# Softmax product moved from VectorE to GpSimd, layer-norm normalisation from GpSimd to ScalarE

**Trace summary.** How to read it: one execution, slowest core, us unless ns; L and a number is a source line. 1 busy time by engine, 2 the same in 40 slices (tenths; PEclk the granted TensorE clock), 3 DMA queues, 4 the chain that set the end, 5 groups by cost and what they waited for, 6 DMA issues and landing times.

```text
span 356.8 us, 8176 instructions
## 1 busy us (share of the span) xinstructions
PE 293.2 (82%) x2890; PEld 194.3 (54%) x2890; DVE 293.7 (82%) x657; ACT 193.4 (54%) x468; POOL 211.2 (59%) x303
## 2 busy tenths in 40 slices
PE   8258397799979999999888899888989888787860
PEld 5257275576647667666555566555545555444330
DVE  3527469499979999999999999998989999989751
ACT  3603165376657666666666666554646665455540
POOL 6303334467767788866666666665655666444475
PEclk9957689899999999999999999998989999989995
DMA  7584747435672453346343344444443444320000
GB/s 278 141 231 130 212 150 243 135 110 131 174 222 82 129 163 108 103 119 162 104 110 99 107 110 109 119 124 126 116 122 101 121 123 113 101 65 17 20 15 29
DMA packets 34554, 44.40 MB, mean 124 GB/s; under 512 B 11856, under 2 KB 28240, under 8 KB 31696
## 3 DMA queue, kind: packets, MB, share of 16 engines
q1 hardware_dynamic: 33952, 43.27, 42.7%
q10 hardware_dynamic: 560, 0.59, 0.5%
HBM read 33.10 MB, written 9.96 MB: 121 GB/s over the span
## 4 chain that ended last, share of the span: by engine, by line
DVE 49%; PE 24%; DMA 11%; issue 10%; SPq 2%; POOL 2%; ACT 1%; POOLq 0%; DVEq 0%; ACTq 0%
DVE row_max L434 23%; PE misc_bank L644 7%; DVE attn L465 6%; DMA q_stack<-max_parts 6%; PE s_bank L548 5%; DVE o_sb L454 5%; PE oT_bank L628 5%; PE t_bank L568 4%; DMA q_scratch<-q_parts 4%; DVE z L478 3%; DVE attnT L471 3%; DVE max_parts L442 2%; DVE recip L460 2%; DVE misc_bank L443 2%; PE qkv_bank L594 1%
## 5 line engine op out<-in xcount | busy, mean ns | idle before, releaser
L347 ACT ACTIVATE probs<-t_bank 128x512 f32<-128x512 f32 x256 | 148.9, 602 | 108.2 <-PE t_bank L568 108.0
L434 DVE TENSOR_REDUCE row_max<-s_bank 128x4 f32<-128x512 f32 x256 | 170.4, 675 | 36.3 <-PE s_bank L548 35.2
L548 PE MATMUL s_bank<-k_stack,q_stack 72*128 72x128 bf16 x1024 | 102.9, 226 | 11.2 <-DMA k_stack<-k_scratch 9.0
L568 PE MATMUL t_bank<-q_stack,k_stack 75*128 75x512 bf16 x256 | 99.7, 393 | 13.6 <-DMA q_stack<-max_parts 12.2
L548 PEld LDWEIGHTS s_bank<-k_stack,q_stack 72*128 72x128 bf16 x1024 | 75.8, 101 | 58.4 <-issue 25.2
L304 POOL TENSOR_TENSOR rstd<-var_eps,minus_half 128x1 f32<-128x1 f32 x32 | 18.0, 563 | 89.2 <-DVE var_eps L486 89.2
L644 PE MATMUL misc_bank<-wo_sb,attnT 128*128 128x256 f32 x128 | 36.9, 412 | 26.4 <-DVE attnT L471 26.3
L187 POOL TENSOR_TENSOR q_rest<-qT,q_parts 128x256 f32<-128x256 f32 x30 | 24.1, 805 | 40.4 <-ACT q_parts L356 40.4
L644 PEld LDWEIGHTS misc_bank<-wo_sb,attnT 128*128 128x128 f32 x128 | 22.2, 192 | 38.1 <-DVE attnT L471 35.9
L356 ACT ACTIVATE qT<-qkv_bank,bq_scaled 128x128 f32<-128x128 f32 x60 | 22.3, 372 | 35.8 <-PE qkv_bank L604 29.7
L306 POOL TENSOR_SCALAR normed<-z,mean_var,rstd 128x256 f32<-128x256 f32 x32 | 39.3, 1228 | 3.3
(11 more groups left out here) (75 smaller groups left out, 348.2 us busy)
## 6 DMA issues: line engine op xcount, KB each, us to landing
q_stack<-q_scratch SPq DMA_DIRECT2D x32, 576.0 KB
q_scratch<-q_parts SPq DMA_DIRECT2D x32, 192.0 KB, 6.3
k_stack<-k_scratch SPq DMA_DIRECT2D x32, 144.0 KB
in_sb<-inputs SPq DMA_DIRECT2D x3, 1024.0 KB, 7.3
x_sb<-x SPq DMA_DIRECT2D x4, 512.0 KB, 5.9
result<-y SPq DMA_DIRECT2D x16, 128.0 KB, 2.1
k_scratch<-k_parts SPq DMA_DIRECT2D x48, 32.0 KB, 3.7
mask_sb<-mask SPq DMA_DIRECT2D x1, 1024.0 KB, 7.0
```

The lines of the kernel that those rows point to most:

```text
L347: nc.scalar.activation(probs[:, u % 2, kv], t_bank[kv % 2][:], ACT.Exp).then_inc(exp_done, 1)
L434: nc.vector.tensor_reduce(row_max[:, u % 2, GROUP * kv:GROUP * (kv + 1)], s_bank[(KV * u + kv) % S_BANKS][:].rearrange("p (g s) -> p g s", ...
L548: mm = nc.tensor.matmul(to[:, g * S:(g + 1) * S], q_stack[0:TERM_ROWS, slot, GROUP * kv + g], k_stack[0:TERM_ROWS, slot, kv], start=(g == ...
L568: mm = nc.tensor.matmul(t_bank[kv % 2][:], k_stack[0:STACK_ROWS, slot, kv], q_stack[0:STACK_ROWS, slot, GROUP * kv:GROUP * (kv + 1)], star ...
```

**Starting point.**

| | before |
|---|---|
| time, median of 3 runs | 358.5 us (357.04 to 364.07) |
| the profiled execution's own time | 358.59 us |
| its span | 356.8 us |
| PE busy | 293.2 us (82%) |
| VectorE (DVE) busy | 293.7 us (82%) |
| ScalarE (ACT) busy | 193.4 us (54%) |
| GpSimd (POOL) busy | 211.2 us (59%) |

**Computes.**

```python
# B, L, S = 16, 128, 128; H = 256; NH = 32 heads; KVH = 8; HD = 8; EPS = 1e-6
q = hidden_state @ Wq + bq
k = encoder_hidden_state @ Wk + bk
v = encoder_hidden_state @ Wv + bv
...
scores = jnp.einsum('bkgld,bksd->bkgls', q, k) * scale
scores = scores + encoder_attention_mask[:, :, None, :, :]
attn = jax.nn.softmax(scores, axis=-1)
out = jnp.einsum('bkgls,bksd->bkgld', attn, v)
out = out.transpose(0, 3, 1, 2, 4).reshape(b, l, H)
out = out @ Wo + bo
x = out + hidden_state
mu = jnp.mean(x, axis=-1, keepdims=True)
var = jnp.var(x, axis=-1, keepdims=True)
return (x - mu) * jax.lax.rsqrt(var + EPS) * gamma + beta
```

**Patch.** VectorE no longer multiplies by the reciprocals; GpSimd does, and signals `attn_ready`. GpSimd's layer norm is cut in two: `deviation` makes 1/std and a shift of one column, -mean times 1/std, and `affine` applies gamma and beta. Between them GpSimd runs the product of the next unit. The normalisation over 256 columns becomes one ScalarE activation with that scale and shift (`norm`), between `max_first` and the third exponential of the phase.

```diff
--- before.py
+++ after.py
@@ -32,7 +32,7 @@
 X_GROUP = 4
 S_BANKS = 3
 INPUT_GROUPS = ((0, 1), (1, 2), (2, 4), (4, 8), (8, 12), (12, 16))
-MAXT_STEPS, FLIP_STEPS, NORM_STEPS, LN_STEPS = 3, 4, 4, 4
+MAXT_STEPS, FLIP_STEPS, NORM_STEPS, LN_STEPS = 3, 3, 4, 4
 STACK_DMAS = 2
 LEAD = KT * D
 VW = 4 * HD
@@ -112,6 +112,7 @@
         var_eps = sb("var_eps", [P, 1], F32)
         minus_half = sb("minus_half", [P, 1], F32)
         rstd = sb("rstd", [P, 1], F32)
+        shift = sb("shift", [P, 1], F32)
         normed = sb("normed", [P, D], F32)
         scaled = sb("scaled", [P, D], F32)
         y = sb("y", [P, 2, D], F32)
@@ -175,10 +176,12 @@
         exp_done = sem("exp_done")
         oT_ready = sem("oT_ready")
         flip_step = sem("flip_step")
+        attn_ready = sem("attn_ready")
         proj_ready = sem("proj_ready")
         x_bo_ready = sem("x_bo_ready")
         norm_step = sem("norm_step")
         ln_step = sem("ln_step")
+        normed_ready = sem("normed_ready")
         yT_ready = sem("yT_ready")
         yT_copied = sem("yT_copied")
 
@@ -295,17 +298,28 @@
             pool.wait_ge(v_later_padded, 1)
             nc.gpsimd.memset(blocks_of(v_later)[:, :, :, 3 * HD:4 * HD], 1.0).then_inc(v_later_padded, 1)
 
-            def layer_norm(u):
-                layer, b = place(u)
+            def deviation(u):
                 if u == 0:
                     pool.wait_ge(consts_set, 1)
                 done = LN_STEPS * u
                 pool.wait_ge(norm_step, NORM_STEPS * (u + 1))
+                need(pool, normed_ready, u)
                 nc.gpsimd.tensor_tensor(rstd[:], var_eps[:], minus_half[:], ALU.pow).then_inc(ln_step, 1)
                 pool.wait_ge(ln_step, done + 1)
-                nc.gpsimd.tensor_scalar(normed[:], z[:], mean_var[:, 0:1], rstd[:, 0:1],
-                                        ALU.subtract, ALU.mult).then_inc(ln_step, 1)
-                pool.wait_ge(ln_step, done + 2)
+                nc.gpsimd.tensor_scalar(shift[:], mean_var[:, 0:1], rstd[:, 0:1], -1.0,
+                                        ALU.mult, ALU.mult).then_inc(ln_step, 1)
+
+            def normalise(u):
+                pool.wait_ge(flip_step, FLIP_STEPS * u + 2)
+                need(pool, flip_step, FLIP_STEPS * u)
+                o = o_sb[:].rearrange("p (n c) -> p n c", c=2 * HD)
+                nc.gpsimd.tensor_tensor(attn[:].rearrange("p (n d) -> p n d", d=HD), o[:, :, 0:HD],
+                                        recip[:].unsqueeze(2).broadcast_to([P, HEADS, HD]), ALU.mult).then_inc(attn_ready, 1)
+
+            def affine(u):
+                layer, b = place(u)
+                done = LN_STEPS * u
+                pool.wait_ge(normed_ready, u + 1)
                 nc.gpsimd.tensor_tensor(scaled[:], normed[:], rows_sb[:, layer, D:2 * D], ALU.mult).then_inc(ln_step, 1)
                 if layer == 1:
                     need(pool, y_left[u % 2], 16 * ((u - BATCH) // 2))
@@ -326,7 +340,11 @@
 
             for t in range(-AHEAD, UNITS + 5):
                 if live(t - 4):
-                    layer_norm(t - 4)
+                    deviation(t - 4)
+                if live(t - 3):
+                    normalise(t - 3)
+                if live(t - 4):
+                    affine(t - 4)
                 if live(t - 3):
                     add_bo(t - 3)
                 if 2 <= t + AHEAD < UNITS:
@@ -371,6 +389,12 @@
                 need(act, max_rows_loaded[u % 2], 16 * (u // 2))
                 nc.scalar.activation(max_parts[0:HEADS, u % 2], maxT_ps, ACT.Copy).then_inc(max_high, 1)
 
+            def norm(u):
+
+                act.wait_ge(ln_step, LN_STEPS * u + 2)
+                nc.scalar.activation(normed[:], z[:], ACT.Identity, bias=shift[:, 0:1],
+                                     scale=rstd[:, 0:1]).then_inc(normed_ready, 1)
+
             def copy_yT(b):
                 act.wait_ge(yT_ready, b + 1)
                 nc.scalar.activation(in_sb[:, b, 0].rearrange("p k l -> p (k l)"), qkv_bank[:, 0:KT * L],
@@ -394,6 +418,8 @@
                 exp(g + 1)
                 if live(t - 1):
                     max_first(t - 1)
+                if live(t - 4):
+                    norm(t - 4)
                 exp(g + 2)
                 if live(t + AHEAD):
                     read_q(t + AHEAD, 0)
@@ -451,6 +477,7 @@
             def flip_o(u):
 
                 dve.wait_ge(oT_ready, 2 * (u + 1))
+                need(dve, attn_ready, u)
                 nc.vector.transpose(blocks(o_sb[:]), oT_bank[:].rearrange("p (n b l) -> p b n l", n=4, b=4)
                                     ).then_inc(flip_step, 1)
 
@@ -459,14 +486,8 @@
                 o = o_sb[:].rearrange("p (n c) -> p n c", c=2 * HD)
                 nc.vector.reciprocal(recip[:], o[:, :, HD]).then_inc(flip_step, 1)
 
-            def normalise(u):
-                dve.wait_ge(flip_step, FLIP_STEPS * u + 2)
-                o = o_sb[:].rearrange("p (n c) -> p n c", c=2 * HD)
-                nc.vector.tensor_tensor(attn[:].rearrange("p (n d) -> p n d", d=HD), o[:, :, 0:HD],
-                                        recip[:].unsqueeze(2).broadcast_to([P, HEADS, HD]), ALU.mult).then_inc(flip_step, 1)
-
             def flip_attn(u):
-                dve.wait_ge(flip_step, FLIP_STEPS * u + 3)
+                dve.wait_ge(attn_ready, u + 1)
                 need(dve, proj_ready, u)
                 nc.vector.transpose(attnT[:].rearrange("p k (b l) -> p b k l", b=4),
                                     attn[:].rearrange("p (b k c) -> p b k c", b=4, k=KT)).then_inc(flip_step, 1)
@@ -474,7 +495,7 @@
             def residual(u):
                 dve.wait_ge(proj_ready, u + 1)
                 dve.wait_ge(x_bo_ready, u + 1)
-                need(dve, ln_step, LN_STEPS * (u - 1) + 2)
+                need(dve, normed_ready, u)
                 nc.vector.tensor_tensor(z[:], proj_ps, x_bo[:], ALU.add).then_inc(norm_step, 1)
                 dve.wait_ge(norm_step, NORM_STEPS * u + 1)
                 nc.vector.bn_stats(stats[:], z[:]).then_inc(norm_step, 1)
@@ -520,8 +541,6 @@
                 if live(t - 1):
                     max_rows(t - 1)
                 maximum(t, 3)
-                if live(t - 3):
-                    normalise(t - 3)
                 maximum(t, 4)
                 if live(t - 3):
                     flip_attn(t - 3)
```

**Effect.** Run time went down by 5.0%.

| | before | after |
|---|---|---|
| time, median of 4 runs | 358.49 us | 340.38 us (337.49 to 344.38) |
| ratio to before | | 0.950 (95% interval 0.9452 to 0.9547) |
| the profiled execution's own time; its span | 358.59; 356.8 us | 340.19; 338.3 us |
| PE busy | 293.2 us (82%) | 292.6 us (86%) |
| VectorE (DVE) busy | 293.7 us (82%) | 271.5 us (80%) |

What follows compares the result with a forecast made beforehand. VectorE was taken to set the pace where the change acts; 12 us from layer 1 and 6 us from layer 0 made 18 us off 358.5, say 341 us, range 333 to 351 us.

Steps and rivals of the forecast that it cites:

- The path: Output projection of each unit waits 1.20 us for attnT, written by VectorE; layer 1 units shorten by about 0.75 us each.
- The product is hidden on GpSimd: Product between recip and flip_attn: 1.0 to 1.5 us on GpSimd, hidden within 2.2 us of room.
- GpSimd's total: GpSimd gives up normed (39.3 us) for the product, so its total stays much the same.
- What the product cost on VectorE: Product attn leaves VectorE: 32 instructions, 26.0 us in all, 0.81 us mean, 0.92 us in the unit shown.
- The normalisation on ScalarE: ScalarE gains one pass per unit, busy only 38 of 60 us; exponentials slip about half a microsecond into slack.
- 6 us from layer 0: Layer 0, PE busy 55.97 of 60 us: at most 0.6 us a unit, taken as 0.45 us for 14 units.
- 12 us from layer 1: The 16 units of layer 1: path shortens by about 0.75 us each, 12 us.
- The prediction's way to slower: Normalisation precedes a ScalarE exponential, layer 0 rstd may start late: 1.1 us a unit, near 368 us; slower 0.07.

**Why the prediction was right in its total, and where its terms were not.**

The main cause of the gain is that VectorE, which sets the pace, no longer runs the product of 128x256 with the softmax reciprocals: with this product alone moved to GpSimd the kernel took 339.7 us, with both moves 340.4 us. The period of a unit (one layer of one batch entry; here units 13 to 18 of 32) follows the time that this product takes on VectorE, and hardly anything else:

| kernel | product on VectorE | period of a unit | time |
|---|---|---|---|
| before | 0.92 us | 9.31 us | 358.5 us |
| normalisation alone moved to ScalarE | 0.57 us | 8.96 us | 350.8 us |
| product on VectorE, reciprocals in PSUM | 0.42 us | 8.81 us | 347.0 us |
| product alone moved to GpSimd | none | 8.48 us | 339.7 us |
| both moved (the change) | none | 8.49 us | 340.4 us |

The three kernels in the middle were timed in a later round, in which the kernel before took 356.2 to 364.1 us; their ratios to the kernel before are 0.9785, 0.968 and 0.9458. The first 0.50 us off the product comes back whole in the period, and of the last 0.42 us some 0.33 us does; where the other 0.09 us went, no run here shows.

- **The path.** The prediction said that VectorE's list sets the period, by way of VectorE's transpose of the product and the output projection behind it, and that a unit would shorten by 0.75 us. It shortened by 0.82 us (9.31 to 8.49 us), and TensorE's wait for the transposed product fell from 1.20 to 0.19 us. Right.
- **The product is hidden on GpSimd.** It was put at 1.0 to 1.5 us within 2.2 us of room. It takes 0.63 us and ends 1.47 us before VectorE uses it. The estimate, made from GpSimd's normalisation of 1.23 us, was too high, on the safe side: the normalisation has one full tile and two columns as inputs, while GpSimd's additions of two full tiles took 0.73 us in the same profile. GpSimd's total, put at much the same, fell from 211.2 to 194.0 us.
- **What the product cost on VectorE.** The prediction took 0.92 us as the work of an instruction. Of that, 0.50 us was a wait: it was issued just behind an addition that GpSimd ran from SBUF to SBUF (`x_bo`, the output bias added to the residual input), and it was held up until that was nearly done. With the reciprocals, one of its two inputs, in PSUM it took 0.42 us in every unit, most often in the same place beside the same addition, and the time fell to 347.0 us; this edit removes no instruction. So of the 0.82 us a unit, some 0.50 us came from the end of the collision and 0.33 us from the end of the work itself. By the ratios to the kernel before, 3.2% of the 5.0% can be had without moving anything (0.968 against 0.950). The Trainium skill's page "SBUF — State Buffer", section "Who interferes with whom", says that a VectorE instruction with two SBUF inputs contends with a GpSimd instruction that reads SBUF, and one with at most one SBUF input, outside the two-port modes, does not; the runs agree, with 0.92 us against 0.42 us.
- **The normalisation on ScalarE.** The prediction counted on slack there and gave it no term of its own. Right for the sum: with the product alone moved, the time was 339.7 us, as good as with both. Alone, the normalisation's move gives 2.2% (350.8 us; interval 1.3 to 3.0%), because GpSimd's addition then starts earlier and overlaps less of the product; once the product has left VectorE, there is no collision left to soften.
- **The terms of the sum.** The prediction had 6 us from layer 0 and 12 us from layer 1, 18 in all, and the spans differ by 18.5 us. The two terms came out too, but not from the causes that it gave for them. The same step of the same units (mean and variance of units 13, 15, 28 and 31; unit 15 is the last of layer 0), first before, then after:

```profile
189.96 0.17 DVE L484 BATCH_NORM_AGGREGATE mean_var<-stats 128x2 f32<-128x6 f32 x1
...
208.59 0.17 DVE L484 BATCH_NORM_AGGREGATE mean_var<-stats 128x2 f32<-128x6 f32 x1
...
332.65 0.18 DVE L484 BATCH_NORM_AGGREGATE mean_var<-stats 128x2 f32<-128x6 f32 x1
...
350.44 0.18 DVE L484 BATCH_NORM_AGGREGATE mean_var<-stats 128x2 f32<-128x6 f32 x1
```

```profile
185.68 0.17 DVE L505 BATCH_NORM_AGGREGATE mean_var<-stats 128x2 f32<-128x6 f32 x1
...
202.65 0.17 DVE L505 BATCH_NORM_AGGREGATE mean_var<-stats 128x2 f32<-128x6 f32 x1
...
312.45 0.18 DVE L505 BATCH_NORM_AGGREGATE mean_var<-stats 128x2 f32<-128x6 f32 x1
...
332.29 0.18 DVE L505 BATCH_NORM_AGGREGATE mean_var<-stats 128x2 f32<-128x6 f32 x1
```

The lead is 4.3 us at unit 13, 5.9 us at unit 15, 20.2 us at unit 28 and 18.2 us at unit 31. So layer 0 gave 5.9 us and layer 1 12.2 us. In layer 0 it was not 0.45 us in each of 14 units: units 13, 14 and 15 gave some 0.83 us each, and all units before them 3.5 us together. TensorE projects q, k and v while most of those run and has little to give. In the profile after, it is busy for all of one stretch of 18 us there:

```profile
132.00:150.00 18.00, 18.00 (x203) 12.96 (x206) 16.62 (x40) 13.98 (x37) 12.92 (x24) 1.00 0.42 111
```

In layer 1 the 13 units from 15 to 28 gave 14.3 us, where 13 times 0.82 us is 10.7 us. The other 3.6 us are for the most part units of the profile before that took 9.4 to 10.4 us; in the five longest of them, 9.7 us and more, TensorE's granted clock was below full (0.84 to 0.86 in units 19, 21 and 26, 0.97 and 0.98 in units 22 and 27), while it stayed at 1.00 (the 2.4 GHz level) after. The same stretch, before and then after:

```profile
227.00:246.00 19.00, 16.34 (x154) 10.40 (x150) 17.05 (x38) 10.72 (x25) 12.11 (x16) 0.91 0.42 119
```

```profile
227.00:246.00 19.00, 18.18 (x201) 11.78 (x194) 17.98 (x43) 13.13 (x31) 11.43 (x19) 1.00 0.51 145
```

From 227 to 300 us the mean clock is 0.95 in the profile before and 1.00 in those of the four other kernels here. Whether a shorter product on VectorE brings this clock about, or one profile had the lower one by chance, no run here tells. The prediction's 12 us for layer 1 are thus partly luck: 10.7 us from its cause, 3.6 us beside it, and 2.0 us lost again behind unit 28.

- **The drain of the pipeline**, which the prediction left out, gave back 2.0 us. One unit there (unit 29) takes 7.88 us after and 5.83 us before. The prediction's way to slower, the normalisation in ScalarE's order ahead of an exponential, shows itself here. The kernel after, ScalarE, GpSimd and PE:

```profile
313.55 0.27 POOL L309 TENSOR_SCALAR shift<-mean_var,rstd 128x1 f32<-128x1 f32 x1
313.85 0.60 ACT L395 ACTIVATE normed<-z,shift,rstd 128x256 f32<-128x256 f32 x1 [0.41 <-POOL shift L309]
...
314.36 1.06 ACT L365 ACTIVATE probs<-t_bank 128x512 f32<-128x512 f32 x2
...
314.99 0.56 PE L587 MATMUL t_bank<-q_stack,k_stack 75*128 75x512 bf16 x1 [1.26 <-ACT probs L365]
```

TensorE waits 1.26 us for an exponential that stands behind the normalisation, where it waited 0.24 us before. That is the smaller part. With the normalisation alone moved, TensorE's wait in the same unit is as long, and the unit takes 6.29 us:

```profile
327.10 0.39 PE L583 MATMUL t_bank<-q_stack,k_stack 75*128 75x512 bf16 x1 [1.25 <-ACT probs L354]
327.42 1.07 PE L643 MATMUL oT_bank<-probs,v_later 128*32 128x256 f32 x16
```

The granted clock is 1.00 there (324 to 331 us), and 0.79 from 312 to 320 us in the kernel after, where the same 16 matmuls of the product with V take longer:

```profile
315.48 1.94 PE L647 MATMUL oT_bank<-probs,v_later 128*32 128x256 f32 x16
```

As an estimate from these profiles, about 0.5 us of the 2.0 us goes with the wait (6.29 against 5.83 us) and about 1.6 us with the lower clock (7.88 against 6.29 us), though one of the kernels still runs the product on VectorE. Why the clock fell in that one profile is not shown.

**What to carry to other kernels.**

An instruction's time in a trace is not always its work: compare its shortest occurrences with its usual ones, and look at what ran beside the long ones. Here 424 ns against 924 ns, with a GpSimd instruction beside the long ones, was the sign that VectorE's product waited; putting one of its inputs in PSUM confirmed it, and took the wait away without moving anything. A move to another engine is worth what the engine that sets the pace is rid of, and the receiver only needs to be done before the next use: of the two moves here one made the whole gain, and the other could have stayed undone.

**What was not expected of the hardware.**

The product with the softmax reciprocals, 256 elements a partition with one strided and one broadcast input, took 625 ns on GpSimd and 421 ns on VectorE without the collision (with the reciprocals in PSUM), a ratio of 1.5; with the collision VectorE was the slower one (814 ns in the mean). The Trainium skill's page "GPSIMD Engine Reference", section "Key points", has VectorE about twice as fast for elementwise work; at this size the measured ratio is smaller.

The collision goes both ways: GpSimd's next subtraction (q_rest) began while VectorE's product was still running and took 0.85 us instead of 0.67 us. And the held-up product ended 0.28 us after the recorded end of GpSimd's addition, both in the kernel before (185.56 against 185.28 us) and with the normalisation alone moved (194.47 against 194.19 us), although alone it takes 0.42 us; the profile's spans on GpSimd are rough, and whether the two overlap in part or the recorded end is late can't be read from them.
